# Two-layer graph attention: reads of packed words moved from VectorE to ScalarE, the division and the empty-row mean moved from VectorE to GpSimd

## What was changed

`read_words` of layer 0 runs wholly on ScalarE: it reads the second half too (a cast into the packed words and a scaled copy into the sign words), with the place in the order of its instructions given in `tile`. VectorE's `read_words` does nothing in layer 0. In both layers the last two steps of VectorE's epilogue (the row sums times the reciprocal, and the empty-row mean added) go to GpSimd, as two multiplications and an addition ahead of its ELU steps, linked by a new semaphore `row_step`; VectorE's epilogue ends with the reciprocal. In layer 1's preparation VectorE waits for the last `row_step` of layer 0 before it writes `total` anew.

```diff
--- before.py
+++ after.py
@@ -155,6 +155,7 @@
         norm_done = sem("norm_done")
         h_mean_ready = sem("h_mean_ready")
         elu_step = sem("elu_step")
+        row_step = sem("row_step")
         norm_ready = sem("norm_ready")
         centred = sem("centred")
         squared = sem("squared")
@@ -205,7 +206,7 @@
         x_in_loaded = sem("x_in_loaded")
         out_stored = sem("out_stored")
 
-        EPI_STEPS = 5
+        EPI_STEPS = 3
         block = ctx.enter_context(nc.Block())
 
 
@@ -277,6 +278,15 @@
                     n = l * TILES + k
                     pool.wait_ge(epi, EPI_STEPS * (n + 1))
                     pool.nop(nofuse=True)
+                    nc.gpsimd.tensor_scalar(e_mid[:, 3, :], mean_wh[:], e_small[:, 0:1], None, ALU.mult)
+                    nc.gpsimd.tensor_scalar(e_mid[:, 0, :], total[:, 0:F], e_small[:, 2:3], None, ALU.mult
+                                            ).then_inc(row_step, 1)
+                    pool.wait_ge(row_step, 2 * n + 1)
+                    pool.nop(nofuse=True)
+                    nc.gpsimd.tensor_tensor(e_mid[:, 0, :], e_mid[:, 0, :], e_mid[:, 3, :], ALU.add
+                                            ).then_inc(row_step, 1)
+                    pool.wait_ge(row_step, 2 * n + 2)
+                    pool.nop(nofuse=True)
                     nc.gpsimd.tensor_scalar(e_mid[:, 1, :], e_mid[:, 0, :], 0.0, None, ALU.min).then_inc(neg_ready, 1)
                     nc.gpsimd.tensor_scalar(e_mid[:, 3, :], e_mid[:, 0, :], 0.0, -1.0, ALU.max, ALU.add
                                             ).then_inc(elu_step, 1)
@@ -394,18 +404,18 @@
                                                    scale=low[:, bass.ds(k, 1)])
                     ins.then_inc(sums_ready[w], 1)
 
-                def read_words(k):
+                def read_words(k, half):
 
                     if l == 1:
                         return
-                    act.wait_ge(chunk_packed, k * CHUNKS + HALF_CHUNKS)
+                    act.wait_ge(chunk_packed, k * CHUNKS + (half + 1) * HALF_CHUNKS)
                     if not (isinstance(k, int) and k == 0):
                         act.wait_ge(split_step, 2 * k)
                     act.nop(nofuse=True)
-                    nc.scalar.copy(packed[:, bass.ds(k * TW, HW)], pack[0][:, 0, :])
-
-                    nc.scalar.activation(sign_words[:, 0:HW], pack[0][:, 1, :], ACT.Copy,
-                                         bias=float(2 ** BITS - 1) / 2, scale=0.5).then_inc(words_read[0], 1)
+                    nc.scalar.copy(packed[:, bass.ds(k * TW + half * HW, HW)], pack[half][:, 0, :])
+
+                    nc.scalar.activation(sign_words[:, half * HW:(half + 1) * HW], pack[half][:, 1, :], ACT.Copy,
+                                         bias=float(2 ** BITS - 1) / 2, scale=0.5).then_inc(words_read[half], 1)
 
                 def negative_exp(k):
                     act.wait_ge(neg_ready, l * TILES + k + 1)
@@ -418,11 +428,13 @@
                         if c == HALF_CHUNKS and not first:
                             scaled_sums(k - 1, 1, narrow)
                         if c == HALF_CHUNKS and next1:
-                            read_words(k + 1)
+                            read_words(k + 1, 0)
                     if next2:
                         signs(k + 2, 0)
                         signs(k + 2, 1)
                     scaled_sums(k, 0, narrow)
+                    if next1:
+                        read_words(k + 1, 1)
                     if not first:
                         negative_exp(k - 1)
                     if next2:
@@ -439,9 +451,11 @@
                 for c in range(EARLY_SIGNS, CHUNKS):
                     signs(0, c)
                     if c == HALF_CHUNKS + 1:
-                        read_words(0)
+                        read_words(0, 0)
                 for c in range(HALF_CHUNKS):
                     signs(1, c)
+                    if c == 1:
+                        read_words(0, 1)
                 with act.If(is_narrow == 1):
                     tiles(True)
                 with act.Else():
@@ -633,6 +647,8 @@
                     dve.wait_ge(consts_in, 32)
                     link(nc.vector.tensor_copy(powers[:], powers_f[:]))
                 dve.wait_ge(params_in, 16 * 5 * (l + 1))
+                if l == 1:
+                    dve.wait_ge(row_step, 2 * TILES)
                 link(nc.vector.tensor_tensor(total[:, 0:F], w_twice, w_twice, ALU.mult))
                 nc.vector.tensor_reduce(one_col[:, 4:5], total[:, 0:F], AX.X, ALU.add).then_inc(row_squares, 1)
                 dve.wait_ge(wt_done, l + 1)
@@ -779,14 +795,11 @@
 
 
                 def read_words(k, half):
-                    if l == 0 and half == 0:
+                    if l == 0:
                         return
                     n = l * TILES + k
                     dve.wait_ge(chunk_packed, n * CHUNKS + (half + 1) * HALF_CHUNKS)
-                    if l == 0:
-                        nc.vector.tensor_copy(packed[:, bass.ds(k * TW + half * HW, HW)], pack[half][:, 0, :])
-                    if not (l == 0 and isinstance(k, int) and k == 0):
-                        dve.wait_ge(split_step, 2 * n)
+                    dve.wait_ge(split_step, 2 * n)
 
                     nc.vector.tensor_scalar(sign_words[:, half * HW:(half + 1) * HW], pack[half][:, 1, :],
                                             float(2 ** BITS - 1), 0.5, ALU.add, ALU.mult).then_inc(words_read[half], 1)
@@ -857,9 +870,6 @@
                     then(nc.vector.tensor_scalar(empty, den, 0.0, None, ALU.is_equal))
                     then(nc.vector.tensor_tensor(full, den, empty, ALU.add))
                     then(nc.vector.reciprocal(inv, full))
-                    then(nc.vector.tensor_scalar(e_mid[:, 0, :], total[:, 0:F], inv, None, ALU.mult))
-                    then(nc.vector.scalar_tensor_tensor(e_mid[:, 0, :], mean_wh[:], empty, e_mid[:, 0, :],
-                                                        ALU.mult, ALU.add))
 
 
                 def tile(k, narrow, first=False, next1=True, next2=True):
```

## The computation

```python
def layer(x, adj, W, a, slope):               # slope 0.2 in layer 0, 0.01 in layer 1
    h = jnp.maximum(_layernorm(x, axis=-1), 0.0)
    Wh = h @ W
    e = leaky_relu((Wh @ a[:64])[:, None] + (Wh @ a[64:])[None, :], slope)
    scores = jnp.where(adj > 0, e, very_negative)
    attention = softmax(scores, axis=1)        # a row without neighbours: the mean of all rows
    return x + elu(attention @ Wh)

x = layer(x, adj, L0_gnn_W, L0_gnn_a, 0.2)
x = layer(x, adj, L1_gnn_W, L1_gnn_a, 0.01)
```

## Baseline

| before | |
|---|---|
| median of 3 runs | 1520.7 us (1520.58 to 1522.32) |
| span of the profiled execution | 1520.1 us |
| TensorE matmul busy | 1340.8 us (88%) |
| VectorE busy | 1301.2 us (86%) |
| ScalarE busy | 1271.4 us (84%) |
| GpSimd busy | 413.1 us (27%) |
| DMA, over the span | 290.16 MB, 191 GB/s |

### Profiler output for the unedited kernel

One profiled execution on the slowest core, in us unless ns is written; L12 is line 12 of the kernel. 1 busy time (PEld: TensorE's weight loads), 2 busy tenths in 40 slices (PEclk: granted clock), 3 DMA queues, 4 the chain that ended last, 5 costly groups with the idle time before them and its releaser, 6 DMA issues.

```text
span 1520.1 us, 79027 instructions
## 1 busy us (share of the span) xinstructions
PE 1340.8 (88%) x28890; PEld 1311.3 (86%) x28890; DVE 1301.2 (86%) x4199; ACT 1271.4 (84%) x1765; POOL 413.1 (27%) x772
## 2 busy tenths in 40 slices
PE   3289999999999999999999646999999999999997
PEld 3179888888888888888888536999999999999997
DVE  7889999999999999999999986777777777777775
ACT  3578888788888888888888349999999999999994
POOL 0002333222233332222333200223332233323233
PEclk9589999999999999999999867999999999999999
DMA  6499999999999999999999220000000000000000
GB/s 170 167 335 356 354 349 353 346 351 356 351 352 349 350 351 346 356 351 353 351 349 347 66 112 4 7 7 7 7 8 8 7 7 7 8 8 7 7 7 10
DMA packets 100417, 290.16 MB, mean 191 GB/s; under 512 B 29984, under 2 KB 30240, under 8 KB 99872
## 3 DMA queue, kind: packets, MB, share of 16 engines
q1 hardware_dynamic: 92192, 281.32, 52.3%
q0 software_dynamic: 8192, 8.40, 1.6%
HBM read 285.41 MB, written 4.26 MB: 191 GB/s over the span
## 4 chain that ended last, share of the span: by engine, by line
PE 86%; issue 5%; DVE 4%; ACT 0%; POOL 0%; DVEq 0%; POOLq 0%; ACTq 0%
PE acc_steep L538 33%; PE acc_shallow L538 32%; PE pack L525 20%; PE feat L494 1%; DVE mask L597 0%; ACT sign L353 0%; DVE mask L607 0%; DVE adj_in L751 0%; DVE adj_in L715 0%; DVE adj_in L713 0%; DVE work L821 0%; DVE adj_in L617 0%; DVE adj_in L599 0%; PE turn L481 0%; DVE total L851 0%
## 5 line engine op out<-in xcount | busy, mean ns | idle before, releaser
L353 ACT ACTIVATE sign<-thresholds,s_row 128x1024 bf16<-128x1024 f32 x1024 | 1084.6, 1143 | 3.0 <-PE pack L525 3.0
L538 PE MATMUL acc_steep<-steep_values,work 128*128 128x130 f16 x8192 | 564.8, 220 | 13.4 <-DVE work L821 7.3
L538 PE MATMUL acc_shallow<-shallow_values,work 128*128 128x130 f16 x8192 | 559.0, 220 | 1.0 <-issue 1.0
L538 PEld LDWEIGHTS acc_steep<-steep_values,work 128*128 128x128 fp8e4 x8192 | 484.1, 97 | 17.4 <-issue 17.3
L538 PEld LDWEIGHTS acc_shallow<-shallow_values,work 128*128 128x128 fp8e4 x8192 | 480.7, 97 | 0.0
L525 PE MATMUL pack<-powers,sign 128*128 128x8 bf16 x8192 | 440.6, 166 | 13.2 <-ACT sign L353 8.9
L525 PEld LDWEIGHTS pack<-powers,sign 128*128 128x128 bf16 x8192 | 386.6, 96 | 13.9 <-issue 13.9
L743 DVE TENSOR_SCALAR mask<-adj_in 128x1024 fp8e4<-128x1024 int32 x512 | 339.8, 712 | 15.0 <-DVE e_mid L861 11.8
L525 PE MATMUL pack<-powers,mask 128*128 128x8 bf16 x4096 | 265.3, 166 | 68.3 <-issue 53.6
L280 POOL TENSOR_SCALAR e_mid<-e_mid 128x64 f32<-128x64 f32 x128 | 78.7, 615 | 904.8 <-DVE e_mid L861 904.8
L525 PEld LDWEIGHTS pack<-powers,mask 128*128 128x128 fp8e4 x4096 | 243.1, 96 | 88.6 <-issue 88.5
(11 more groups left out here) (166 smaller groups left out, 782.1 us busy)
## 6 DMA issues: line engine op xcount, KB each, us to landing
adj_in<-in_adj SPq DMA_DIRECT2D x512, 512.0 KB, 5.0
thresholds<-threshold SPq DMA_DIRECT2D x4, 2048.0 KB, 9.4
x_in<-in_x POOLq DMA_DIRECT2D x64, 32.0 KB, 5.4
x_after_layer<-x_out POOLq DMA_DIRECT2D x64, 32.0 KB, 6.1
x_in<-x_after_layer POOLq DMA_DIRECT2D x64, 32.0 KB, 1.9
out_x<-x_out POOLq DMA_DIRECT2D x64, 32.0 KB, 1.8
packed_adj<-in_x SPq DMA_DIRECT2D x2, 512.0 KB, 5.4
adj_in<-x_after_layer SPq DMA_DIRECT2D x2, 512.0 KB, 5.8
```

What stands on the lines that cost most here:

```text
L353: nc.scalar.activation(sign[:, c % SIGN_SLOTS, :], thresholds[:, c * CHUNK:(c + 1) * CHUNK], ACT.Sign, bias=s_row[:, bass.ds(k, 1)]).then_ ...
L538: mm = pe.matmul(acc[w][:, 0:values.shape[2] * C1], work[:, w, b, :], values[:, b, :, :].rearrange("p t c -> p (t c)"), start=(b == 0), st ...
```

## Expected

The prediction took VectorE as layer 0's bound at 12.13 us per tile, then TensorE at 11.1 us: 1520.7 - 64 (1.03 us on about 62 tiles) + 3 for GpSimd's chain = about 1460 us, 8 times in 10 between 1440 and 1494 us.

## On the chip

Faster: a run takes 2.2% less time than it did.

| | before | after |
|---|---|---|
| median of 4 runs each | 1520.64 us | 1487.64 us |
| ratio | | 0.9782 (0.9769 to 0.9796) |
| span of the profiled execution | 1520.1 us | 1485.3 us |
| VectorE's first reduction for layer 1, i.e. where layer 0's tiles end | 852.91 us | 808.50 us |
| from there to the end | 667.2 us | 676.8 us |

A forecast was written before the change was run, and what follows sets the result against it.

The forecast's parts named there:

- VectorE sets layer 0's pace, so work taken from it counts there: Layer 0: VectorE, busy 189.79 of 200 us, sets the 12.13 us tile period; in layer 1 work taken from it buys nothing.
- The period would fall to the busiest engine's work, 11.1 us (TensorE): Layer 0: TensorE needs 12.13 x 0.917 = 11.1 us per tile and finishes last, saving 1.03 us on about 62 tiles.
- Taking the division and the mean from VectorE is worth its 0.77 us per tile: Layer 0: VectorE loses 0.77 us per tile by these steps, and with the second half's reads falls to 10.7 us.
- In layer 1 ScalarE's phase shifts once, with no loss per tile: Layer 1: GpSimd's two extra steps, about 1 us, delay the exponential's input; one phase shift, signs being made ahead of TensorE.
- The longer GpSimd chain costs some 3 us at the layer change and at the end: Layer change and kernel end: GpSimd's longer chain adds an estimated 3 us in all.
- The loads may hold part of the gain back: Layer 0: adjacency loads at 351 GB/s, engines 98% busy, would need about 384 GB/s at 11.1 us per tile.
- The strongest way to the other side: Both layers: ScalarE stalls 1 us at every tile's exponential, giving back 64 us in layer 1 and most of layer 0's gain.

## Review

### Why the prediction had the direction and not the size

The prediction forecast 1460 us and measured was 1487.64 us: 33 us gained where 61 were forecast. That work taken from VectorE shortens layer 0 was right; what the period would fall to, and that layer 1 would lose nothing, were wrong. The time lies near the upper end of the stated 1440 to 1494 us, but what held it there was not the loads, the one reason that the sum named for a smaller gain in layer 0.

- **VectorE sets layer 0's pace, so work taken from it counts there.** Right as far as another wait does not take its place. Layer 0 went from 12.13 to 11.40 us per tile, and 0.73 us on some 61 tiles is the 44.4 us by which its end moved.
- **The period would fall to the busiest engine's work, 11.1 us (TensorE).** This is the main error, 44 us instead of 64. Two things in it failed. The period was set by no engine's work but by two closed chains of waits in program order, both about 11.4 us long: ScalarE reads the second half of the packed words, VectorE splits them and works to the reciprocal, GpSimd divides, ScalarE's exponential waits, and only behind it come the signs and the next read (22.8 us for two tiles); and ScalarE reads the second half behind five signs, VectorE unpacks, makes the fourth mask behind that, TensorE packs it, and ScalarE's next read of the first half waits for the pack (11.38 us for one). With only the exponential moved two signs later the period stayed at 11.38 us; with only the fourth mask made ahead of the split it was 11.20 us; with both it was 10.86 us and the kernel took 1444.03 us, with not one operation fewer. And TensorE did not need 11.1 us: it ran at 10.86 us there. The 11.1 was the busy share of its matmuls, whose ends are modelled, taken for work. The busy share of its weight loads gives the same work in all three kernels: 177.51 of 200 us at 12.13 us is 10.77 us per tile before, 189.25 at 11.40 is 10.79 after, and 198.46 at 10.86 is 10.78 with both loops cut.
- **Taking the division and the mean from VectorE is worth its 0.77 us per tile.** Wrong in this change. With the reads alone moved to ScalarE the kernel took 1471.7 us, 16 us less than with both parts, at a period of 11.36 us in which VectorE alone set the pace. With the division moved too, VectorE's work did fall, to 10.80 us per tile (11.40 less a wait), although its steep unpack now took 2.05 instead of 1.76 us; but it waited 0.60 us per tile for ScalarE, and the gain was gone. The sum had no price for GpSimd's longer chain in a tile of layer 0, and the text reckoned its added steps at about 1 us from an operation of layer 1. In layer 0 the two products and the sum took 3.19 us (514.91 to 518.10), and they stand in the first of the two loops.
- **In layer 1 ScalarE's phase shifts once, with no loss per tile.** Wrong: layer 1 and the end took 9.6 us more. The premise that signs are made ahead of TensorE holds for one tile, but ScalarE, at 197.52 of 200 us before, had too little spare time to win the delay back: it waited 0.56 us at every other exponential, and TensorE did 4154 weight loads in 200 us instead of 4227. With the exponential moved two signs later, GpSimd's chain as long as before, it did 4227 again and the layer took 666.8 us (1476.3 less 809.51), so the place of the exponential behind the longer chain is the cause. The division is the part that brings it: layer 1 took 676.4 us with the division alone moved and 667.8 us (1470.5 less 802.70) with the reads alone. By which wait TensorE loses its 0.28 us in two tiles the trace does not name.
- **The longer GpSimd chain costs some 3 us at the layer change and at the end.** No run shows it. With the exponential late and the chain as long as in the change, the stretch from the end of layer 0's tiles took 666.8 us, against 667.2 us before.
- **The loads may hold part of the gain back.** They did not: 374 GB/s at a DMA share of 1.01 looked full, and the run with both loops cut moved 393 GB/s at 1.02. The traces of both kernels say so too: in 400 to 600 us the load queue waited for VectorE's masks to free its buffers for 121.7 us before and 112.8 us after.
- **The strongest way to the other side, 1525 us by a 1 us stall at the exponential of every tile of both layers**, named the right wait and overrated its price. ScalarE did wait 0.93 us per tile in layer 0, but without that wait the period fell only from 11.40 to 11.38 us, since the second loop held it; and in layer 1 it waited at every other tile only, which cost 9.23 instead of 9.09 us per tile. The 1525 us were also added up wrongly: 1460 plus 64 us for layer 1 is 1524, and most of layer 0's gain given back would come on top, to about 1580 us.

The main cause of the measured 33 us, then: the reads of the second half moved off VectorE bring about 50 us by themselves (1471.7 against 1521.45 us), and the division on GpSimd takes 16 us of it back. About 9 us of these lie in layer 1, by the longer chain to ScalarE's exponential, which the late exponential shows. About 6 us lie in layer 0 (its end at 808.50 instead of 802.70 us). There the division lengthens the first loop by GpSimd's products and the second by the slower steep unpack; no run tells the two apart, and the late exponential alone brought nothing there (its end at 809.51 us).

### What to carry to other kernels

When the pace-setting engine gets less to do, the next bound is not only the second-busiest engine: follow each moved operation to what waits for it, through every engine's program order and back to itself, and divide the length of that loop by the tiles that it spans. Two loops can be of equal length, so cutting one and seeing no change does not clear it; cut both. A busy share that includes waits, or a DMA share near 1, is not a limit: the same loads went from 0.98 at 351 GB/s to 1.02 at 393 GB/s.

### What the runs showed of the hardware

The same operation of GpSimd was three to four times as long in layer 0 as in layer 1 by the trace's records (which overlap in layer 0: the pair took 2.72 us there, 514.91 to 517.63, and 0.86 us in layer 1, 1212.98 to 1213.84). Its two products took 1440 and 1776 ns in the mean in 200 to 800 us, and 447 and 432 ns in 940 to 1440 us of the changed kernel. In layer 0 they run beside VectorE's four masks, in layer 1 while VectorE waits. The end of layer 0 shows that it is the masks: there they run out, first to one and then to none (VectorE and GpSimd, changed kernel).

```profile
799.88 0.69 DVE L759 TENSOR_SCALAR mask<-adj_in 128x1024 fp8e4<-128x1024 int32 x1
...
799.92 0.96 POOL L281 TENSOR_SCALAR e_mid<-mean_wh,e_small 128x64 f32<-128x64 f32 x1 [3.39 <-DVE e_small L872]
800.88 0.43 POOL L282 TENSOR_SCALAR e_mid<-total,e_small 128x64 f32<-128x64 f32 x1
...
808.00 0.45 POOL L281 TENSOR_SCALAR e_mid<-mean_wh,e_small 128x64 f32<-128x64 f32 x1 [1.77 <-DVE e_small L872]
808.43 0.43 POOL L282 TENSOR_SCALAR e_mid<-total,e_small 128x64 f32<-128x64 f32 x1
```

Beside one mask the first product alone is long (0.96 us), and without a mask both are as short as in layer 1. The DMA engines are not the reason: they still moved 217 GB/s from 799 to 801 us, when the second product took 0.43 us. The long products are part of the loop through ScalarE's exponential, 22.80 us for two tiles: with the pair at 0.86 us it would be 22.80 - 1.86 = 20.94 us, about 10.5 us per tile, an estimate.

The other direction shows in VectorE's steep unpack in layer 0, in the changed kernel (200 to 800 us) and then with the reads alone moved (200 to 780 us):

```profile
L834 DVE TENSOR_SCALAR work<-steep_words 128x512 uint16<-128x512 uint16 x424 | 108.8, 325 | 0.0
```

```profile
L822 DVE TENSOR_SCALAR work<-steep_words 128x512 uint16<-128x512 uint16 x412 | 90.9, 289 | 0.0
```

With GpSimd's maximum and its last two sums now beside it (507.37 to 509.05 us, the unpack from 507.54), an unpack takes 325 instead of 289 ns, 0.29 us for the eight of a tile. The Trainium skill, SBUF — State Buffer, section "Who interferes with whom", says that VectorE's `tensor_scalar` in a two-port mode and GpSimd take one pair of ports from each other, and that whichever issues first holds it for its whole instruction. The times agree with that in both directions. That the two engines slow each other is shown; that the ports are the reason is likely, but the trace does not show them.

The loads' 393 GB/s was reached by a core running alone. The Trainium skill, HBM Reference, section "Specifications (TRN2)", gives about 358 GB/s as a core's share and about 425 GB/s for a core that streams alone; the 393 GB/s lie above the first and below the second, and a rival built on the first would have been wrong here.
